# Attention units: the reciprocal of the row sums emitted after the next unit's second group of scores

### Which function is being tuned?

```python
x1 = layernorm(x + causal_attention(x))            # 8 query heads, 2 key heads of 128
nodes = {-1: x1}
for c in range(6):                                  # 6 nodes, each with its own weights
    q = ew[c,0] * (nodes[in_q] @ We[eq] + be[eq])
    k = ew[c,1] * (nodes[in_k] @ We[ek] + be[ek])
    v = ew[c,2] * (nodes[in_v] @ We[ev] + be[ev])
    scores = (q @ Wq[c]) @ (k @ Wk[c]).T / sqrt(128)    # per head, 8 heads, 2048 x 2048
    ctx = softmax(scores) @ (v @ Wv[c])
    nodes[c] = act_w[c] * (ctx @ Wo[c]) + q
out = layernorm(x1 + layernorm(nodes[5], ln_g, ln_b))
```

### What does the change do?

The end of `tail` becomes a function of its own, `recip_part`: the wait for the last products, the logarithm, the reciprocal's exponential and the cast. A unit calls the previous unit's `recip_part` after it has emitted its second group of scores (with their exponential) and ahead of `prev_finish`; before, these instructions came with `tail`, after the first group of scores. Behind the last unit of a block `recip_part` follows `tail` at once. The calls for the nodes change in the same way as those of the causal stage.

```diff
--- before.py
+++ after.py
@@ -490,7 +490,7 @@
 
         def attn_unit(pair, h_kv, qb, qh3, kh3, vh_fn, ctx_dst, causal, negC_col,
                       first_exp_waits=(), rscale=None, prev_finish=None, r_bf=None,
-                      par=0, prev_tail=None):
+                      par=0, prev_tail=None, prev_recip=None):
             n_kt = (qb * 4 + 4) if causal else KT
             ngrp = n_kt // 4
             exp_marks = []
@@ -555,6 +555,8 @@
                 prev_tail()
             if ngrp > 1:
                 emit_scores(1)
+            if prev_recip is not None:
+                prev_recip()
             if prev_finish is not None:
                 prev_finish()
             if ngrp > 1:
@@ -568,8 +570,10 @@
             def tail():
                 emit_pv_quad(ngrp - 1)
                 gPE.inc(pv_last[0])
-                pv_done = gPE.n
-                gPE.wait(SE, pv_done)
+                pv_done[0] = gPE.n
+
+            def recip_part():
+                gPE.wait(SE, pv_done[0])
                 SE.activation(out=rowb[64:65, 512 * par:512 * par + 512],
                               in_=psM_u[0:1, 0:512], func=AF.Ln,
                               bias=sc_fm[0:1, 43:44])
@@ -584,6 +588,7 @@
                 VE.tensor_copy(out=r_bf, in_=rowb[64:65, 512 * par:512 * par + 512])
                 rec_done[0] = gEV.n
 
+            pv_done = [0]
             rec_done = [0]
 
             def finish():
@@ -598,7 +603,7 @@
                 bank_free[mbank] = (gEV, gEV.n)
                 VE.tensor_tensor(out=ctx_dst, in0=psY_u, in1=rbc_sb, op=OP.mult)
                 bank_free[ybank] = (gEV, gEV.n)
-            return tail, finish
+            return tail, recip_part, finish
 
         def emit_ln(src, dst, eps, affine):
             gSE.wait(VE)
...
```

More of the change, by code:

```diff
@@ L789, in build_nc @@
             tails = []
+            recs = []
             for pair in range(8):
@@ L793, in build_nc @@
                 pt = tails[-1] if tails else None
[L794 to L799, removed]
+                pr_ = recs[-1] if recs else None
+                t, rcp, f = attn_unit(pair, kvh, qb, A3, khA,
+                                      lambda kt, kvh=kvh: Cv[:, kt, kvh * 128:kvh * 128 + 128],
+                                      Dc[:, pair, :], True, pair,
+                                      first_exp_waits=(few if pair == 0 else []),
+                                      prev_finish=pf, r_bf=Dq[0:1, pair % 2, 0:512],
+                                      par=pair % 2, prev_tail=pt, prev_recip=pr_)
                 tails.append(t)
+                recs.append(rcp)
                 fins.append(f)
             tails[-1]()
+            recs[-1]()
             fins[-2]()
@@ L999, in build_nc @@
                     pt = tails[-1] if tails else None
[L1000 to L1006, removed]
+                    pr_ = recs[-1] if recs else None
+                    t, rcp, f = attn_unit(h, h, qb, A3, B3,
+                                          lambda kt, h=h: Cv[:, kt, h * 128:(h + 1) * 128],
+                                          Dc[:, h, :], False, h,
+                                          first_exp_waits=(few if h == 0 else []),
+                                          rscale=30 + c, prev_finish=pf,
+                                          r_bf=mask_sb[0:1, h % 2, :], par=h % 2,
+                                          prev_tail=pt, prev_recip=pr_)
                     tails.append(t)
+                    recs.append(rcp)
                     fins.append(f)
                 tails[-1]()
+                recs[-1]()
                 fins[-2]()
```

### What does the profiler show before the change?

The page is one execution under the profiler, slowest core; times in us unless marked ns, Lnnn a source line. Parts: engine busy times, 40 slices in busy tenths (PEclk is TensorE's granted clock), DMA queues, the critical chain, the costliest instruction groups (busy, mean ns, idle before and its releaser), DMA issues.

```text
span 7731.3 us, 67834 instructions; the slowest of 8 cores (7665.5 to 7731.3 us)
## 1 busy us (share of the span) xinstructions
PE 5710.3 (74%) x22250; PEld 2150.7 (28%) x22250; DVE 1746.5 (23%) x2473; ACT 2452.9 (32%) x2040; POOL 59.1 (1%) x71
## 2 busy tenths in 40 slices
PE   6455668777796778977779967789777799656655
PEld 3112123222342223422224422234222234212211
DVE  3432222111113112131112131121311121332233
ACT  1123302454123452114441234421144411224422
POOL 0000000000000000000000000000000000000000
PEclk8678778899897999978989979999799988678777
DMA  3000031000320012410003300124100033000000
GB/s 82 11 28 28 19 90 33 17 11 11 71 59 13 12 22 49 98 28 11 11 11 82 78 16 11 22 47 101 28 11 11 11 82 77 6 25 12 18 28 22
DMA packets 179542, 271.77 MB, mean 35 GB/s; under 512 B 5696, under 2 KB 116608, under 8 KB 179222
## 3 DMA queue, kind: packets, MB, share of 16 engines
q0 software_dynamic: 69680, 111.42, 8.5%
q10 hardware_dynamic: 96128, 113.25, 4.7%
q1 hardware_dynamic: 13414, 42.76, 1.7%
HBM read 286.55 MB, written 67.11 MB: 46 GB/s over the span
## 4 chain that ended last, share of the span: by engine, by line
PE 55%; ACT 21%; DVE 11%; issue 8%; DMA 4%; DVEq 1%; ACTq 0%; SPq 0%; POOLq 0%
PE psS L57 27%; PE psA L57 21%; ACT Dm L57 16%; ACT rowb L57 4%; PE psY L57 4%; PE psM L57 3%; DVE LNw L57 3%; DVE Dm L57 3%; DVE rowb L57 2%; DVE psS L57 1%; DMA x1w<-x 1%; DVE mask_sb L57 1%; DVE x1w L57 1%; DMA nsc<-x1w 1%; DMA A<-nsc 1%
## 5 line engine op out<-in xcount | busy, mean ns | idle before, releaser
L57 ACT ACTIVATE Dm<-psS,negC 128x2048 bf16<-128x2048 f32 x848 | 1668.0, 1967 | 2112.6 <-PE psS L57 1916.7
L57 PE MATMUL psS<-A,B 128*128 128x512 bf16 x3392 | 944.6, 402 | 402.5 <-ACT Dm L57 378.9
L57 DVE CAST mask_sb<-rowb 1x512 bf16<-1x512 f32 x192 | 79.7, 415 | 2929.3 <-ACT rowb L57 2929.3
L57 PE MATMUL psA<-Dm,Wb 128*128 128x512 bf16 (+1 forms) x2624 | 675.8, 417 | 87.8 <-DVE Dm L57 82.9
L57 PE MATMUL psY<-Dm,Cv 128*128 128x512 bf16 x1696 | 510.8, 430 | 265.9 <-DVE Dm L57 220.4
L57 PE MATMUL psA<-Dm,Cv 128*128 128x512 bf16 x1696 | 502.7, 425 | 263.9 <-DVE Dm L57 220.4
L57 PE MATMUL psM<-Dm,on_b 128*1 128x512 bf16 x1808 | 545.7, 421 | 159.5 <-ACT Dm L57 156.0
L57 PEld LDWEIGHTS psS<-A,B 128*128 128x128 bf16 x3392 | 320.2, 99 | 1038.5 <-issue 900.4
L57 PE MATMUL psS<-Dm,Wb 128*128 128x512 bf16 (+1 forms) x2624 | 602.8, 384 | 0.0
L57 PE MATMUL psA<-Dm,on_b 128*1 128x512 bf16 (+1 forms) x1712 | 494.8, 415 | 8.3 <-DVE Dm L57 8.3
L57 DVE TENSOR_SCALAR Dm<-psA,be_fm 128x512 bf16<-128x512 f32 x240 | 180.2, 751 | 1005.0 <-PE psA L57 966.4
(11 more groups left out here) (115 smaller groups left out, 3703.3 us busy)
## 6 DMA issues: line engine op xcount, KB each, us to landing
A<-nsc ACTq DMA_DIRECT2D x36, 1024.0 KB, 12.4
Wb<-ffn_We POOLq DMA_DIRECT2D x15, 2048.0 KB, 14.1
qsp<-Dm SPq DMA_DIRECT2D x6, 4096.0 KB, 24.1
Dm<-qsp ACTq DMA_DIRECT2D x24, 1024.0 KB, 6.4
nsc<-x1w POOLq DMA_DIRECT2D x20, 1024.0 KB, 11.1
x1w<-x ACTq DMA_DIRECT2D x32, 512.0 KB, 3.3
B<-x1b ACTq DMA_DIRECT2D x16, 1024.0 KB, 22.1
Wb<-ffn_Wv POOLq DMA_DIRECT2D x6, 2048.0 KB, 18.7
```

Source lines behind the costliest of these rows:

```text
L57: r = f(*a, **k)
```

### How long did it take before?

| what | value |
|---|---|
| time, median of 2 runs | 7840.23 us (7796.42 to 7884.03) |
| the profiled execution's own time | 7732.35 us |
| its span | 7731.3 us, slowest of 8 cores (7665.5 to 7731.3) |
| TensorE matmul busy | 5710.3 us, 74% |
| ScalarE busy | 2452.9 us, 32% |
| VectorE busy | 1746.5 us, 23% |
| big exponentials (128 x 2048), 848 of them | 1668.0 us, 1967 ns each |
| ScalarE's idle time before them | 2112.6 us, 1916.7 of it ended by scores |
| chain that ended last, by engine | PE 55%, ACT 21%, DVE 11%, issue 8%, DMA 4% |

### Did it help?

The edit cost 7.8% of the run time.

The changed kernel takes 8308.33 us (median of 12 runs; lowest 8304.30). Its ratio to the kernel before is 1.0784, with a 95% interval from 1.0748 to 1.0819.

What follows compares the result with a forecast made beforehand. It took a chain through four engines at the handover between heads to set the pace. Losses of 474 us (nodes) and 72 us (causal stage), together 546 us, on 7840 us led to 8370 us, range 8270 to 8470.

Steps and rivals of the forecast that it cites:

- The gain of the second exponential: At a head handover on ScalarE: the second exponential starts 1.32 us after the first ends, instead of 1.71.
- The shift of the tail: At each handover, everything from logarithm to third exponential (8.48 us) shifts 3.29 us later as one chain.
- The clock: TensorE's product behind the idle stretch already runs at half speed (1.86 us for four matmuls), so little was added.
- the sum of the nodes: Heads 2 to 7 of each query block: 144 handovers in the nodes lose 474 us.
- The causal stage: 24 more handovers in the causal stage, at an estimated 3 us each, lose 72 us.
- The base: Time of the kernel before that the forecast stood on: 7840 us, the median of two runs.
- The way to the other side: VectorE's copy might not wait for the cast: half a microsecond less per handover, near 7750 us; faster given 0.01.

### Why was the prediction right?

The main cause of the measured 7.8% is order in VectorE's queue. Three units meet at a handover from one unit's attention to the next's. The change moved the reciprocal of the unit just ended behind the second exponential of its successor, and the cast of that reciprocal stayed ahead of the copy and the multiply of the unit before it, which free the PSUM bank that the successor's first value product needs. With the cast taken off VectorE, all else as in the changed kernel, the time fell from 8308.33 to 7523.24 us; with the copy delayed by 3.06 us of idle multiplies in the otherwise unchanged kernel before, the time rose by 7.89%, the same as by the change (7.84%).

- **The gain of the second exponential.** It was said that the second exponential would start 1.32 us after the first instead of 1.71. Measured over 144 handovers: 0.40 us earlier (3.70 to 3.30 us from start to start). Right, and worthless by itself: with VectorE's queue cleared, the old and the new place of the logarithm on ScalarE differ by 0.06 us per handover (9.81 and 9.75 us from the first to the third exponential).
- **The shift of the tail.** It was read as a rigid chain, logarithm, reciprocal, cast, copy, multiply, value product, scores, that would move by 1.32 + 1.97 = 3.29 us. Measured: the first to the third exponential grew by 3.65 us (10.54 to 14.19). From the second exponential's start to the value product's start it is 6.06 us on average instead of 2.35, 3.71 more, less the 0.40 gained: 3.31, as forecast. The steps of the chain lie on three engines, ScalarE, VectorE and TensorE; the prediction said four. TensorE's idle stretch ahead of that product, forecast to grow from 2.57 to nearly 6 us, grew from 2.59 to 5.90 on average.
- **The clock.** The prediction called the product behind the idle stretch half speed already, from its 1.86 us for four matmuls. The trace of the kernel before shows it: the granted clock was 0.50 from 1581.54 to 1583.40, and 1.00 from 1575.40 to 1578.97, where the four score matmuls at 1577.63 took 1.02 us. That a longer stretch would add little was the author's estimate. Measured, the mean from the value product's start to the third exponential's start went from 4.50 to 4.84 us, 0.34 us per handover or about 50 us in 144; the first four value products behind the stretch took over 1.7 us in 104 of the 144 handovers before and in all 144 of the changed kernel. This term was left out of the sum, and it accounts for what the sum of the nodes lacked (474 us forecast, 519 measured). In the changed kernel's rows the first products behind the 5.87 us of idleness took 1.87 us for four, the scores two steps later 1.80, and the products after those 1.03; the granted clock was 0.50 from 1678.83 to 1682.42 and 1.00 from 1684.06 on.
- **The causal stage.** 24 handovers at an estimated 3 us, 72 us in all; measured 90 us, 3.7 us each. Under-sized: the 3 us lay below the 3.29 us of the chain that they were taken from. What makes up the rest was not followed. In the handover looked at, in the second query block, it was not the clock: the first four value products took 1.86 us behind 9.06 us of idleness, and 1.87 us behind 5.78 us at the same place in the kernel before, both at a granted clock of 0.50.
- **The base.** The forecast of 8370 us stood on the median of two runs, 7840 us; the ratio puts the kernel before at 7704 us. The base was 136 us too high and the loss (604 us, against 546 forecast) 58 us too low. That the time came out within 62 us of the forecast is partly luck: the two errors cancel in part, which leaves 78 us, and the forecast stood 16 us below its own sum (7840 + 546 = 8386) without a stated reason. The share, 7.0% from 546 / 7840, was 7.8%.
- **The way to the other side.** It was that the copy might not wait for the cast, at half a microsecond gained per handover. It does wait: in the changed kernel the copy starts 0.10 us after the cast's end and 4.13 us after the broadcast it reads. In these rows the waiting cast held the copy behind it, whose input was there. The gain that such a kernel would have was under-sized: 0.8 us per handover with the cast gone (10.54 to 9.75), and 2.9% of the time, of which the attention stretches account for 132 us, 1.7%; the rest was not followed.

### What carries over to other kernels?

When work is moved later on one engine, follow its last consumer: here a 0.41 us cast, on an engine busy 23% of the span, waited 3.3 us longer and held the copy and the multiply queued behind it, and that cost 7.8%. Emit what frees a buffer ahead of what waits for newer work, or take the waiting instruction off that engine. The test is cheap: look in the timeline for an instruction that starts right behind its predecessor on the engine although its own input was long there.

### What was not expected of the hardware?

TensorE lost its full clock even behind idle stretches of 1.93 us, the mean with the finish put ahead of the reciprocal in the changed kernel (7601.12 us). In one handover of it the stretch was 1.91 us; the four value products behind it took 1.13 us, but the four matmuls for the row sums after them 1.86 and the scores 1.68. The granted clock was 1.00 in the idle stretch (1487.70 to 1489.60) and 0.50 later, from 1490.45 to 1493.75, so the level fell while the work was already running. Handovers in which it stayed at 1.00 from the first value product to the scores, the same as those whose second and third exponential start less than 5.8 us apart, numbered 14 of 144 before, 27 with the finish first and none in the changed kernel. In turn, lengthening the stretch from 2.57 to 5.87 us cost only 0.34 us more on average, since most of the price was already paid: from the value product to the third exponential it took 3.10 us in the fastest handovers before, 4.50 on average before and 4.84 in the changed kernel.
